# Attention stage of a four-layer kernel: transposes ahead of the scores, maxima added head by head, and three operations moved between VectorE and ScalarE

### What does this kernel compute?

```python
def _L0_attn_ref(x):                      # x: (4, 1024, 256)
    D_MODEL, NUM_HEADS, HEAD_DIM, DILATION, SEGMENT, OFFSET = 256, 16, 16, 2, 256, 0
    b, n, d = x.shape
    n_seg = n // SEGMENT
    k = SEGMENT // DILATION
    local_idx = OFFSET + DILATION * jnp.arange(k)
    global_idx = SEGMENT * jnp.arange(n_seg)[:, None] + local_idx[None, :]
    xs = x[:, global_idx, :]
    qh = xs.reshape(b, n_seg, k, NUM_HEADS, HEAD_DIM)
    scale = 1.0 / jnp.sqrt(jnp.asarray(HEAD_DIM, dtype=xs.dtype))
    scores = jnp.einsum('bsqhd,bskhd->bshqk', qh, qh) * scale
    attn = jax.nn.softmax(scores, axis=-1)
    seg_out = jnp.einsum('bshqk,bskhd->bsqhd', attn, qh)
    a_os = seg_out.reshape(b, n_seg * k, d)
    a_denoms = a_os.sum(axis=-1)
    def mix(o_b, den_b, idx_b):
        sums = jnp.zeros((n,), o_b.dtype).at[idx_b].add(den_b)
        alphas = den_b / sums[idx_b]
        return jnp.zeros((n, d), o_b.dtype).at[idx_b].add(o_b * alphas[:, None])
    return jax.vmap(mix)(a_os, a_denoms, idx)

x = L0_attn_x
x = _layernorm(x + _L0_attn_ref(x), axis=-1)
...
```

### What was edited?

On TensorE the step no longer begins with the scores: the transposes of the input, of the output and of the maxima are issued first, then the scores. The copy of the turned maxima from `psM` to `shift` was a VectorE multiplication into two masked halves (`spread`, 128x256 out) and is now a plain ScalarE copy (`keep_max`, 128x128). The maxima are added head by head: eight matmuls of 128 columns in a step for four of 256. The high part of the maximum moves from ScalarE to VectorE, and the sum of a row over all heads from VectorE to ScalarE, where it is the accumulated output of a copy. The steps of ScalarE and VectorE are put in a new order. The subtraction that gives the low part of the turned input comes one step earlier on VectorE, behind the maxima of its step, and the exponent comes behind the other copies on ScalarE.

```diff
--- before.py
+++ after.py
@@ -108,11 +108,9 @@
     m = Scope(nc, held, "const")
     c["headmask_each"] = m.sb("headmask_each", [P, HG * UH])
     c["headmask"] = m.sb("headmask", [P, UH])
-    c["pick_each"] = m.sb("pick_each", [P, UH // 2, 2, 2])
-    c["pick_row"] = m.sb("pick_row", [P, UH // 2])
-    c["parity_each"] = m.sb("parity_each", [P, 2, UH])
-    c["pick"] = m.sb("pick", [P, UH // 2, P], F32R)
-    c["parity"] = m.sb("parity", [P, 2])
+    c["pick_each"] = m.sb("pick_each", [P, UH, 2])
+    c["pick_row"] = m.sb("pick_row", [P, UH])
+    c["pick"] = m.sb("pick", [P, UH, P], F32R)
     c["eidx"] = m.sb("eidx", [P, NE])
     c["iota_s"] = m.sb("iota_s", [P, SLOTS + 1])
     c["iota_p"] = m.sb("iota_p", [P, 1])
@@ -120,9 +118,9 @@
     c["picked"] = m.sem("picked")
 
 
-FIRST_STEPS = 11
+FIRST_STEPS = 8
 CONSTANT_STEPS = 3
-PICK_STEPS = 4
+PICK_STEPS = 3
 ROWS = P // HG
 
 
@@ -133,8 +131,7 @@
     g.memset(c["ident"][:], 0.0).then_inc(filled, 1)
     g.memset(c["headmask_each"][:], 1.0).then_inc(filled, 1)
     g.memset(c["pick_each"][:], 0.0).then_inc(filled, 1)
-    g.memset(c["parity_each"][:], 0.0).then_inc(filled, 1)
-    pool.wait_ge(filled, 4)
+    pool.wait_ge(filled, 3)
 
     g.affine_select(out=c["ident"][:], in_=c["ident"][:], compare_op=ALU.not_equal, fill=1.0,
                     base=0, pattern=[[-1, P]], channel_multiplier=1).then_inc(filled, 1)
@@ -142,11 +139,9 @@
                     base=0, pattern=[[-HD, HG * UH]], channel_multiplier=1).then_inc(filled, 1)
     for a in range(HG):
         if a > 0:
-            pool.wait_ge(filled, 4 + 2 + 2 * a)
+            pool.wait_ge(filled, 3 + 2 + a)
         g.affine_select(out=c["pick_each"][:], in_=c["pick_each"][:], compare_op=ALU.not_equal, fill=1.0,
-                        base=-a * ROWS, pattern=[[-2, UH // 2], [-UH, 2], [-1, 2]], channel_multiplier=1).then_inc(filled, 1)
-        g.affine_select(out=c["parity_each"][:], in_=c["parity_each"][:], compare_op=ALU.not_equal, fill=1.0,
-                        base=-a * ROWS, pattern=[[-1, 2], [-2, UH]], channel_multiplier=1).then_inc(filled, 1)
+                        base=-a * ROWS, pattern=[[-1, UH], [-UH, 2]], channel_multiplier=1).then_inc(filled, 1)
     g.affine_select(out=c["headmask_each"][:], in_=c["headmask_each"][:], compare_op=ALU.is_ge, fill=0.0,
                     base=HD - 1, pattern=[[HD, HG * UH]], channel_multiplier=-1).then_inc(filled, 1)
     pool.wait_ge(filled, FIRST_STEPS)
@@ -156,11 +151,10 @@
 
     v = nc.vector
     dve.wait_ge(c["filled"], FIRST_STEPS)
-    v.tensor_reduce(c["pick_row"][:], c["pick_each"][:].rearrange("p n a b -> p n (a b)"), X, ALU.add).then_inc(c["picked"], 1)
-    v.tensor_reduce(c["parity"][:], c["parity_each"][:], X, ALU.add).then_inc(c["picked"], 1)
+    v.tensor_reduce(c["pick_row"][:], c["pick_each"][:], X, ALU.add).then_inc(c["picked"], 1)
     v.tensor_reduce(c["headmask"][:], c["headmask_each"][:].rearrange("p (a j) -> p j a", a=HG), X, ALU.add).then_inc(c["picked"], 1)
-    dve.wait_ge(c["picked"], 3)
-    v.tensor_copy(c["pick"][:], c["pick_row"][:].unsqueeze(2).to_broadcast([P, UH // 2, P])).then_inc(c["picked"], 1)
+    dve.wait_ge(c["picked"], 2)
+    v.tensor_copy(c["pick"][:], c["pick_row"][:].unsqueeze(2).to_broadcast([P, UH, P])).then_inc(c["picked"], 1)
 
 
 def fill_constants(nc, c, pool):
@@ -193,7 +187,8 @@
         prob = [m.sb(f"prob{i}", [P, PH, P]) for i in range(2)]
         mx = [m.sb(f"mx{i}", [P, PH]) for i in range(2)]
         negmax = [m.sb(f"negmax{i}", [P, HG, ROWS], F32R) for i in range(2)]
-        shift = [m.sb(f"shift{i}", [P, 2, P], F32R) for i in range(2)]
+        shift = [m.sb(f"shift{i}", [P, P], F32R) for i in range(2)]
+        spare = m.sb("spare", [P, D])
         outT = [m.sb(f"outT{i}", [P, UPS, P]) for i in range(2)]
         rden = [m.sb(f"rden{i}", [P, NH]) for i in range(2)]
         heads = [m.sb(f"heads{i}", [P, D]) for i in range(2)]
@@ -320,11 +315,10 @@
                     return
                 p, half = at
                 wait(pe, shift_ready, p + 1)
-                for n in range(UH // 2):
+                for j in range(UH):
                     for a in range(HG):
                         rows = slice(a * ROWS, (a + 1) * ROWS)
-                        last = nc.tensor.matmul(psS[half][:, a * UH + 2 * n:a * UH + 2 * n + 2, :].rearrange("p a t -> p (a t)"),
-                                                c["pick"][rows, n, :], shift[half][rows].rearrange("p a t -> p (a t)"),
+                        last = nc.tensor.matmul(psS[half][:, a * UH + j, :], c["pick"][rows, j, :], shift[half][rows],
                                                 start=False, stop=True, skip_group_check=True)
                 last.then_inc(shifted, 1)
 
@@ -364,12 +358,12 @@
                 last.then_inc(xT_raw, 1)
 
             def step(i, k):
-                score(i, k)
-                turn_max(i, k)
                 at = segment(i, k, -2)
                 if at is not None:
                     turn_x(*at, i + 1 + (k + 2) // 4)
                 turn_out(i, k)
+                turn_max(i, k)
+                score(i, k)
                 add_max(i, k)
                 gather(i, k)
 
@@ -380,15 +374,23 @@
 
         @block.scalar
         def _(act):
-            def high(i, k):
-                at = pair(i, k, 0)
+            def keep_max(i, k):
+                at = pair(i, k, 1)
                 if at is None:
                     return
                 p, half = at
-                wait(act, max_ready, p + 1)
-                wait(act, max_turned, p - 1)
-                nc.scalar.activation(negmax[half][:, :, 0:UH], mx[half][:].rearrange("p (a j) -> p a j", a=HG),
-                                     ACT.Copy, scale=-1.0).then_inc(hi_ready, 1)
+                wait(act, max_turned, p + 1)
+                wait(act, shifted, p - 1)
+                nc.scalar.activation(shift[half][:], psM[:], ACT.Copy).then_inc(shift_ready, 1)
+
+            def total(i, k):
+                at = segment(i, k, 5)
+                if at is None:
+                    return
+                seg, q = at
+                wait(act, heads_ready, seg * 2 + 2)
+                wait(act, fin, seg * 4)
+                nc.scalar.activation(spare[:], heads[q][:], ACT.Copy, accum_out=small[q][:, 0:1]).then_inc(fin, 1)
 
             def exponent(i, k):
                 at = pair(i, k, 1)
@@ -421,15 +423,16 @@
                 nc.scalar.activation(xTh[q][:], psT[:], ACT.Copy).then_inc(xT_ready, 1)
 
             def step(i, k):
-                exponent(i, k)
-                high(i, k)
+                keep_max(i, k)
                 at = segment(i, k, -2)
                 if at is not None:
                     keep_x(*at)
-                keep_out(i, k)
+                total(i, k)
                 at = segment(i, k, -1)
                 if at is not None:
                     augment(*at, i + 1 + (k + 1) // 4)
+                exponent(i, k)
+                keep_out(i, k)
                 at = segment(i, k, 3)
                 if at is not None:
                     weights.high_slice(act, at[0], w0_high)
@@ -463,15 +466,15 @@
                 wait(dve, negmax_ready, p - 1)
                 v.tensor_reduce(mx[half][:], psS[half][:], X, ALU.max).then_inc(max_ready, 1)
 
-            def spread(i, k):
-                at = pair(i, k, 1)
+            def high(i, k):
+                at = pair(i, k, 0)
                 if at is None:
                     return
                 p, half = at
-                wait(dve, max_turned, p + 1)
-                wait(dve, shifted, p - 1)
-                v.tensor_tensor(shift[half][:], psM[:].unsqueeze(1).to_broadcast([P, 2, P]),
-                                c["parity"][:].unsqueeze(2).to_broadcast([P, 2, P]), ALU.mult).then_inc(shift_ready, 1)
+                wait(dve, max_ready, p + 1)
+                wait(dve, max_turned, p - 1)
+                v.tensor_scalar(negmax[half][:, :, 0:UH], mx[half][:].rearrange("p (a j) -> p a j", a=HG), -1.0, None,
+                                ALU.mult).then_inc(hi_ready, 1)
 
             def low(i, k):
                 at = pair(i, k, 0)
@@ -496,14 +499,12 @@
                 v.tensor_tensor(heads[q][:].rearrange("p (h d) -> p h d", d=HD), o[:, :, 0:HD],
                                 rden[q][:].unsqueeze(2).to_broadcast([P, NH, HD]), ALU.mult).then_inc(heads_ready, 1)
 
-            def total(i, k):
+            def invert(i, k):
                 at = segment(i, k, 5)
                 if at is None:
                     return
                 seg, q = at
                 den, rec, alpha = (small[q][:, n:n + 1] for n in range(3))
-                wait(dve, heads_ready, seg * 2 + 2)
-                v.tensor_reduce(den, heads[q][:], X, ALU.add).then_inc(fin, 1)
                 row_stats(seg, 1)
                 wait(dve, fin, seg * 4 + 1)
                 v.reciprocal(rec, den).then_inc(fin, 1)
@@ -534,15 +535,15 @@
```

(12 more changed lines are left out.)

### What did one profiled run look like?

How to read it: one execution, slowest core, us unless ns; L and a number is a source line. 1 busy time by engine, 2 the same in 40 slices (tenths; PEclk the granted TensorE clock), 3 DMA queues, 4 the chain that set the end, 5 groups by cost and what they waited for, 6 DMA issues and landing times. The chain is left out here.

```text
span 1464.9 us, 29291 instructions
## 1 busy us (share of the span) xinstructions
PE 1346.3 (92%) x9425; PEld 1207.5 (82%) x9426; DVE 892.5 (61%) x1856; ACT 653.4 (45%) x1174; POOL 748.2 (51%) x695
## 2 busy tenths in 40 slices
PE   6776798999999994999989999999999988999998
PEld 3444687888888883777778999999999978999997
DVE  4898422233323324677578888888888853566656
ACT  3554333233333331666544543543543435555553
POOL 5773197765550003331049887987987957240400
PEclk8998799999999997999999999999999999999999
DMA  4102325232210003210033274474474487465450
GB/s 169 61 30 84 124 70 171 100 143 109 86 60 14 14 15 114 92 58 1 1 116 94 85 196 129 146 197 128 144 200 129 141 257 255 159 216 187 152 204 32
DMA packets 112543, 171.49 MB, mean 117 GB/s; under 512 B 6400, under 2 KB 97664, under 8 KB 106336
## 3 DMA queue, kind: packets, MB, share of 16 engines
q1 hardware_dynamic: 103456, 156.27, 33.2%
q0 software_dynamic: 3408, 9.31, 2.2%
q10 hardware_dynamic: 5616, 5.11, 1.0%
HBM read 115.22 MB, written 55.44 MB: 117 GB/s over the span
## 5 line engine op out<-in xcount | busy, mean ns | idle before, releaser
L2126 PE MATMUL comb_psO<-hand_parts,comb_eh 128*128 (+1 forms) x1024 | 198.8, 292 | 0.0
L1791 ACT ACTIVATE disp_raw<-disp_psL 128x512 f32<-128x512 f32 x128 | 76.6, 598 | 198.7 <-PE disp_psL L1703 112.1
L1104 DVE TENSOR_TENSOR moe_hs<-moe_psH,moe_act_a 128x512 f32<-128x512 f32 x78 | 50.2, 686 | 177.2 <-PE moe_psH L998 140.2
L2126 PEld LDWEIGHTS comb_psO<-hand_parts,comb_eh 128*128 128x128 f32 x1024 | 157.6, 190 | 0.1
L1703 PE MATMUL disp_psL<-disp_ph,hand_xh 128*128 (+1 forms) x512 | 148.0, 289 | 0.8 <-DVE disp_e L1976 0.8
L2245 DVE TENSOR_TENSOR comb_el<-comb_psT,comb_eh 128x512 fp32r<-128x512 f32 x128 | 88.1, 688 | 94.1 <-ACT comb_eh L2160 92.3
L1703 PE MATMUL disp_psL<-disp_ph,hand_xl 128*128 (+1 forms) x512 | 145.1, 283 | 0.0
L1703 PE MATMUL disp_psL<-disp_pl,hand_xh 128*128 (+1 forms) x512 | 145.0, 283 | 0.0
L2126 PE MATMUL comb_psO<-hand_parts,comb_el 128*128 (+1 forms) x512 | 144.7, 283 | 0.0
L1727 PE MATMUL disp_psS<-disp_e,last_x 128*128 128x256 f32 x512 | 133.6, 384 | 4.3 <-POOL disp_e L1885 4.3
L1202 POOL DMA_INDIRECT lin_yg<-sorted_y,table_place x32 | 32.3, 1011 | 190.0 <-POOLq L913 143.3
(11 more groups left out here) (295 smaller groups left out, 3894.0 us busy)
## 6 DMA issues: line engine op xcount, KB each, us to landing
logits<-disp_raw SPq DMA_DIRECT2D x64, 512.0 KB, 4.1
hand_e<-logits SPq DMA_DIRECT2D x32, 1024.0 KB, 6.5
w_raw<-in_w SPq DMA_DIRECT2D x8, 2048.0 KB
disp_wt<-in_w_slot SPq DMA_DIRECT2D x16, 1024.0 KB, 10.3
w_raw<-in_w SPq DMA_DIRECT2D x8, 1024.0 KB
slot_y<-disp_slots SPq DMA_DIRECT2D x64, 128.0 KB, 3.2
disp_bt<-in_b_slot SPq DMA_DIRECT2D x15, 512.0 KB, 4.9
comb_y_in<-slot_y SPq DMA_DIRECT2D x3, 2048.0 KB, 10.5
```

Of the source, the lines that this page charges most:

```text
L1104: v.tensor_tensor(hs[:, cols], psH[:, 2 + h, :], act_a[:, cols], ALU.mult).then_inc(hs_ready, 1)
L1791: nc.scalar.activation(raw[mc % 4][:, half * 2:half * 2 + 2, :], psL[l_bank[mc]][:, half * 2:half * 2 + 2, :], ACT.Copy).then_inc(copied, 1)
L2126: last = nc.tensor.matmul(psO[j % 2][:, 0:D], ep[s % EB][:, i, :], yp[:, bass.ds(odd, 1), ch * D:(ch + 1) * D].rearrange("p a d -> p (a d) ...
```

### How long did it take before?

| | before |
|---|---|
| time, median of 3 runs | 1467.04 us (1466.63 to 1467.55) |
| time of the profiled execution | 1466.65 us |
| its span | 1464.9 us |
| busy share of the span: TensorE, VectorE, ScalarE, GpSimd | 92%, 61%, 45%, 51% |
| first and last exponent of the attention begin | 12.3 us, 127.4 us |
| VectorE busy, 40 to 60 us and 80 to 100 us | 17.86 us and 17.98 us of 20 |
| TensorE, ScalarE, GpSimd busy, 80 to 100 us | 14.92, 10.25, 15.43 us of 20 |
| granted TensorE clock, 20 to 40 us, and 40 to 120 us | 0.80, and 1.00 |

### Faster or slower?

The kernel now needs 0.88% more time.

| | before | changed |
|---|---|---|
| time, median | 1467.30 us (1466.63 to 1470.15, 4 runs) | 1479.40 us (1478.13 to 1480.48, 4 runs) |
| profiled execution, its span | 1466.65 us, 1464.9 us | 1480.25 us, 1478.5 us |
| last row statistics of the attention start | 134.5 us | 152.3 us |
| first product of the experts starts | 182.7 us | 200.7 us |
| last product of the experts starts | 557.4 us | 572.0 us |

The changed kernel is slower: ratio 1.0088, 95% interval 1.0058 to 1.0118, or 12.1 us. The whole loss arises in the attention, which ends 17.8 us later; the first product of the experts is 18.0 us later. The experts' stage then took 371.3 us for 374.7, so 3.4 us of it had gone by their end. These places are read from one profiled execution of each kernel; their spans differ by 13.6 us, the medians by 12.1 us.

The account below looks back on a forecast made before the run. The attention was taken to bound the kernel: 4.15 + 0.2 + 2.8 = 7.15 us a segment, with GpSimd waits 7.65 to 8.45 against 7.06. Over 16 segments +9 to +22 us, discounted to about +10: 1477 us, range 1464 to 1488.

Parts of the forecast that it names:

- The forecast loss in the attention: Attention, 16 segments: waits on GpSimd make a segment 7.65 to 8.45 us against 7.06, adding 9 to 22 us.
- discount: Whole kernel: the 9 to 22 us worked out for the attention was cut to about +10 us, as part may hide.
- The sum without contention: Attention segment without waits on GpSimd: 4.15 + 0.2 + 2.8 = 7.15 us.
- 2.5 and 1.6 us, given for the odd step: VectorE behind the low part: input's low part, update, statistics and division 2.5 us, then maximum and parts 1.6 us.
- the new loop: TensorE and VectorE: scores 0.95, maximum 1.21, high and low about 0.4, transpose and gaps 0.3, near 2.85 us.
- The 7.06 us taken for the kernel before: Attention's two-step period before the change, about 7.06 us, from 60 us over 17 steps.
- VectorE's relief of 0.85 us a segment: VectorE per segment: two `spread` and a sum go, two high parts come, some 0.85 us of busy time off.
- The distribution of the waits: VectorE's odd step: high and low part both fall among GpSimd's maskings, probably the update too, costing 0.5 to 1.3 us a segment.
- The eight narrower additions: Additions of the maxima, eight for four: may be longer, but fit behind the maximum; no size given.

### Why was the prediction right, and where its steps missed?

**The direction and size were right.** Forecast were 1477 us in a range of 1464 to 1488 us against 1467.04; the changed kernel took 1479.40 us, a loss of 12.1 us where about 10 were forecast. The forecast loss in the attention, 9 to 22 us before a discount, came as 17.8 us.

**The main cause is what was named as such: VectorE's new queue runs into GpSimd's maskings.** The change starts GpSimd's four maskings of 1.04 us while VectorE still has the update of a row, the division, the maximum and its two parts ahead, with TensorE idle behind them. A segment has two steps, and this is its odd one; the even one has neither the update nor the four maskings. Where a masking runs, an update of 0.48 us took up to 1.34 us and a high part of 0.17 us up to 0.85 us. With the maskings cut to 2 of 128 columns, the attention of the changed kernel ended 17.7 us earlier (134.6 us for 152.3), that of the kernel before only 2.1 us earlier (132.4 us for 134.5). These ends say too much, as the changed kernel also had the quicker start there. In nine segments of the middle the change lost 1.25 us a segment (8.48 for 7.23 us). At full clock, short maskings took 0.96 us a segment off the changed kernel and 0.29 us off the one before. So contention that the change brought is 0.67 us of the 1.25, the lower TensorE clock 0.38 us and the new order by itself 0.20 us. That the shorter maskings fed TensorE sooner is not the reason in the changed kernel: in all of it TensorE and its weight load waited 2.0 us for them. In the kernel before the weight load alone waited 8.7 us for them, so its 0.29 us may be that and not contention; the contention's share is then up to 0.96 us.

The Trainium skill, SBUF — State Buffer, "Who interferes with whom", says that a VectorE instruction with two SBUF inputs contends with a GpSimd instruction that reads SBUF. The trace agrees: the update has two SBUF inputs and took 1.34 us, ending 0.28 us after the masking that began beside it, while the maximum with its one PSUM input kept 1.21 us in the same stretch. The same section of the Trainium skill calls the shared ports an exclusive lock, which goes to the instruction that issues first. The update waited out a masking in both orders of their recorded starts (0.02 us ahead of it at 89.65 us, 0.11 us behind it at 98.82 us), so no run here shows that the first to start wins. The high part, with one SBUF input, was held too.

**The sum without contention held.** 7.15 us a segment were forecast; the changed kernel with short maskings took 7.14 us where the clock was at full. That it is so near is in part luck: 2.5 and 1.6 us, given for the odd step, are 4.1 and not 4.15 us, and the new loop stands as 2.85 us and as 2.8 us. The 7.06 us taken for the kernel before came from 17 steps counted in 60 us; its exponents give 7.23 us, and 6.94 us with short maskings. VectorE's relief of 0.85 us a segment is real but is spent on the new wait: the scores of a pair now need the maxima of the pair before. The new order on TensorE alone, in the kernel before, made the attention 4.9 us longer and the kernel 0.22% slower (0.08 to 0.37%).

**The distribution of the waits was off.** The prediction had the high and the low part of the odd step both blocked, and the update probably. In the trace the update is blocked in every segment from 40 to 100 us (mean 1.27 us), the high part for part of a masking (mean 0.35 us), and the low part hardly (mean 0.22 us), since the long update leaves time for the maskings to end. The sum of these waits, 0.78 + 2 x 0.18 + 2 x 0.06 = 1.3 us a segment, lies at the upper end of the 0.5 to 1.3 us forecast, and what they cost the segment at full clock was 0.96 us. The kernel before had such waits too (its low part took 0.50 us on average, 0.16 alone, so 0.7 us a segment), but they were mostly hidden, as TensorE's scores waited for the exponent in nearly every step (10.3 us in 16 waits between 40 and 100 us): with short maskings a segment gained 0.29 us. Which one waits matters little: with the subtraction that starts the maskings put back to its old place the update took 0.48 us again, the high and low part together 1.39 us, and the kernel was 0.80% slower than before, for 0.88%.

**The missing step is TensorE's clock.** The sum took every duration at the full clock. Here TensorE idles 2.5 us in the odd step; the granted clock fell from 1.00 to 0.50 behind such a gap, and averaged 0.76 from 60 to 100 us, where it was 1.00 before. The even step, forecast at 2.8 us, took 2.95 us at the full clock (85.95 to 88.90 us) and 4.01 us at half. With eight idle-time matmuls in every second step the clock stayed at 1.00 and the attention ended 5.6 us earlier, so the low clock is about a third of the loss there. It is not a matter of the contention alone, as with short maskings the clock still averaged 0.85.

**The discount came out by luck.** The 9 to 22 us worked out were cut to 10, as part might hide. In the attention nothing hid: it lost 17.8 us, or 1.1 us a segment. 3.4 us of that went in the experts' stage, 371.3 us for 374.7. In the profile of the kernel before, TensorE stands still five times, 5.3 us in all, between 247 and 257 us, with no engine named that it waits for, and the clock falls to 0.50 there. The seven other profiles have no such place but one wait of 3.5 to 4.2 us for GpSimd, and take 369.0 to 371.8 us, also where the attention had hardly moved. So the longer stage may belong to the one profile of the kernel before; this stays open.

**The change only works as a set.** With the scores put in front again and all else changed, the attention ended at 188.9 us and the kernel took 1511.19 us: ScalarE's exponent then stands behind a row sum that waits for the division, and that for transposes behind the scores. The eight narrower additions were no cost worth naming: 0.56 us for 0.50 us at the full clock.

### What carries over to other kernels?

Before an instruction is moved onto VectorE, or moved in its queue, look at what GpSimd does at that moment: an operation of 0.17 us can take 0.85 us there, and a wait taken from one instruction may turn up at the next in the same chain. Shorten the other engine's work in both the old and the new kernel to see what is contention, and compare a segment in the middle of the stage, at the same clock: the difference of the differences tells it, where the ends of the stage gave too much. When two engines begin to wait for each other in turn, price also the clock that TensorE loses in its gaps, and test it by filling them.

### What was not expected of the hardware?

- Eight added matmuls a segment (1.66 us of TensorE time, without use) ended the attention 5.6 us earlier, by keeping the granted clock at 1.00. The kernel was 0.65% slower than before, for 0.88% without them, two figures whose intervals overlap.
- TensorE stayed at half clock while busy most of the time: with the scores put in front again in the changed kernel it was busy 16.2 of 20 us between 20 and 40 us, at a granted clock of 0.50.
- GpSimd loses time too: its second masking took 1.22 us for 1.04 where VectorE's blocked update ended behind the first (90.66 us); before the change the longest was 1.05 us. That the update got in between the two is an inference from these times.
